# The first input products of a recurrence in float32, with the loads reordered

**Profiler page.** How to read it: one execution, slowest core, us unless ns; L and a number is a source line. 1 busy time by engine, 2 the same in 40 slices (tenths; PEclk the granted TensorE clock), 3 DMA queues, 4 the chain that set the end, 5 groups by cost and what they waited for, 6 DMA issues and landing times.

```text
span 386.8 us, 22308 instructions; the slowest of 8 cores (382.5 to 386.8 us)
## 1 busy us (share of the span) xinstructions
PE 349.1 (90%) x8918; PEld 332.8 (86%) x8918; DVE 306.2 (79%) x1778; ACT 212.7 (55%) x993; POOL 218.5 (56%) x409
## 2 busy tenths in 40 slices
PE   0679988999999999999999988899999998979896
PEld 0567877999999999999999888889899996979785
DVE  1568698769556899975578799999788989998884
ACT  4355566534665355456553754556555563775915
POOL 1666647812542276438733686668545664896750
PEclk9999999999999999999999999999999999998999
DMA  4997400001100100020002000020001000110003
GB/s 100 264 318 249 158 5 31 7 3 27 38 4 3 59 4 4 6 59 4 4 3 59 4 3 5 3 59 3 3 5 59 4 4 5 56 31 3 3 2 108
DMA packets 6822, 17.12 MB, mean 44 GB/s; under 512 B 1728, under 2 KB 3008, under 8 KB 6720
## 3 DMA queue, kind: packets, MB, share of 16 engines
q1 hardware_dynamic: 6544, 15.44, 13.4%
q10 hardware_dynamic: 144, 0.27, 0.2%
q0 software_dynamic: 32, 0.00, 0.0%
HBM read 14.62 MB, written 1.08 MB: 41 GB/s over the span
## 4 chain that ended last, share of the span: by engine, by line
PE 65%; DVE 22%; issue 5%; DMA 4%; ACT 2%; SPq 0%; DVEq 0%; ACTq 0%
PE rnn_bank L532 20%; PE hid_bank L532 19%; PE spike_bank L532 14%; PE y_bank L532 13%; DVE dve_bank L976 4%; DVE hid_lo L1073 4%; DMA rows<-big_w 3%; DVE dve_bank L1010 2%; DMA small<-small_w 1%; DVE h_split L1019 1%; DVE w_split L1044 1%; DVE minus_kept L1024 1%; DVE spikes L1013 1%; DVE conv L976 1%; DVE act_g L1053 1%
## 5 line engine op out<-in xcount | busy, mean ns | idle before, releaser
L532 PE MATMUL rnn_bank<-h_split,wh_split 128*128 128x40 f16 (+3 forms) x3060 | 132.0, 182 | 16.3 <-DVE h_split L1019 10.4
L532 PEld LDWEIGHTS rnn_bank<-h_split,wh_split 128*128 128x128 f16 x3060 | 110.1, 98 | 26.1 <-DVE h_split L1019 15.0
L532 PE MATMUL hid_bank<-stream_split,w_split 128*128 128x128 f16 (+1 forms) x1728 | 119.8, 214 | 2.4 <-DVE act_g L1053 2.4
L777 ACT ACTIVATE h_split<-rnn_bank 128x8 f16<-128x8 f32 x255 | 45.1, 177 | 137.1 <-PE rnn_bank L532 135.6
L532 PEld LDWEIGHTS hid_bank<-stream_split,w_split 128*128 128x128 f16 x1728 | 92.7, 98 | 2.7 <-DVE act_g L1053 2.5
L532 PE MATMUL spike_bank<-spikes,v_split 128*128 128x40 f16 (+3 forms) x2040 | 92.0, 180 | 2.6 <-DVE spikes L1013 1.5
L532 PE MATMUL y_bank<-hid_hi,w_split 128*128 128x128 f16 (+1 forms) x864 | 90.6, 214 | 1.6 <-DVE hid_lo L1073 0.8
L1010 DVE TENSOR_TENSOR dve_bank<-spike_bank,minus_kept 128x8 f32<-128x8 f32 x256 | 43.5, 170 | 53.5 <-PE spike_bank L532 51.0
L1190 POOL TENSOR_TENSOR hid<-hid,gates_all 128x256 f32<-128x256 f32 (+1 forms) x72 | 59.6, 830 | 37.1 <-ACT hid L807 22.6
L1201 POOL TENSOR_TENSOR tap_sum<-tap_sum,tap_product 128x128 f32<-128x128 f32 (+2 forms) x114 | 64.8, 580 | 26.4 <-ACT tap_product L830 26.2
L532 PE MATMUL y_bank<-hid_lo,w_split 128*128 128x128 f16 (+1 forms) x432 | 74.5, 214 | 0.0
(11 more groups left out here) (146 smaller groups left out, 437.1 us busy)
## 6 DMA issues: line engine op xcount, KB each, us to landing
rows<-big_w SPq DMA_DIRECT2D x14, 512.0 KB, 10.4
gates_all<-gates_scratch SPq DMA_DIRECT2D x7, 512.0 KB, 4.1
stream<-x_t SPq DMA_DIRECT2D x1, 896.0 KB, 16.5
small<-small_w SPq DMA_DIRECT2D x1, 772.0 KB, 6.1
small<-small_w SPq DMA_DIRECT2D x1, 571.0 KB, 13.1
gates_all<-gates_scratch SPq DMA_DIRECT2D x2, 256.0 KB, 3.3
out_t<-stream SPq DMA_DIRECT2D x2, 256.0 KB, 2.5
small<-small_w SPq DMA_DIRECT2D x1, 384.0 KB, 5.4
```

What stands on the lines that cost most here:

```text
L532: last = nc.tensor.matmul(out, w, v, start=first and j == 0, stop=j == len(pairs) - 1, skip_group_check=True)
L777: nc.scalar.activation(h_split[0][:, :, step(g + 1)], at, ACT.Tanh, scale=1.0 / W_SCALE).then_inc(h_hi_done, 1)
```

**Timings so far.**

- time, median of 3: 389.3 us (388.91 to 398.87)
- profiled execution: 388.83 us, span of its slowest core 386.8 us
- busy in the span: TensorE 349.1 us (90%), DVE 306.2 (79%), GpSimd 218.5 (56%), ScalarE 212.7 (55%)
- granted clock of the slowest core: 0.996 of full speed
- first loads, issue to landing: wx and x_first 384 KB 5.4 us; wh and cond 260 KB 5.6 us; spike part 772 KB 6.1 us; logs 0.5 KB 5.2 us
- TensorE busy from 0 to 10.3 us: 0.82 us

**Computes.**

```python
x = x + rnn(x, cond, Wx, Wh)          # h = tanh(x_t @ Wx.T + h @ Wh.T), 256 steps
x = x + spiking(x, W, V, alpha, cond) # u = a*(u-s) + (1-a)*(W x_t + s @ Vz); s = u > 1, 256 steps
x = x + moe(x, cond, ...)             # 2 shared and 8 routed experts, top 2 by sigmoid scores
x = x + ssm(x, cond, ...)             # 32 taps of conv, projections, scan over time, output product
```

**Change tried.** The first 32 steps' input products take wx and x as loaded, in float32: one pass in place of three, with x scaled by 64 ahead of it. The float16 halves of wx, which the later input products still need, are made in slots 1 (ScalarE, high) and 2 (DVE, low); before, DVE made both ahead of slot 0. ScalarE no longer makes the high half of the first x. SyncE issues the load of the spike part right behind that of wx; before, it waited for wx to land first. The load of `logs` is issued by ScalarE ahead of that of wh; before, by GpSimd.

```diff
+WX_AT = 1
+        x_scaled = sb("x_scaled", [P, KD, RNN_TOK])
         @block.sync
             sp.dma_start(small[:, 0:WH_FROM], small_w[:, 0:WH_FROM]).then_inc(wx_loaded, 16)
+            sp.dma_start(small[:, SPIKE_FROM:REST_FROM], small_w[:, SPIKE_FROM:REST_FROM]).then_inc(spike_loaded, 16)
             sp.wait_ge(wx_loaded, 16)
-            sp.dma_start(small[:, SPIKE_FROM:REST_FROM], small_w[:, SPIKE_FROM:REST_FROM]).then_inc(spike_loaded, 16)
             sp.dma_start(stream[:, :, PAD:PAD + RNN_TOK], x_t[:, :, 0:RNN_TOK]).then_inc(x_loaded, 16)
...
+            def first_inputs(q):
+                x = x_scaled.rearrange("p k (s q b) -> p k s q b", q=2, b=B)
+                out = ps_rnn[q].rearrange("p k (s b) -> p k s b", b=B)
+                for mt in range(KD):
+                    products(out[:, mt], [(wx[:, k, mt * P:(mt + 1) * P], x[:, k, :, q, :]) for k in range(KD)], first=mt == 0)
...
-            pe.wait_ge(wx_lo_done, 1)
-            pe.wait_ge(x_lo_done, 1)
-            rnn_inputs(0, 0)
+            pe.wait_ge(wx_loaded, 16)
+            pe.wait_ge(x_scaled_done, 1)
+            first_inputs(0)
             pe.wait_ge(rnn_ready, RNN_READY)
             for g in range(SLOTS):
                 if g < T - 1:
                     rnn_step(g)
-                for r in range(T // RNN_STEPS):
+                if g == 0:
+                    first_inputs(1)
+                for r in range(1, T // RNN_STEPS):
...
         @block.scalar
+            act.dma_start(logs[:], logs_w).then_inc(logs_loaded, 16)
             act.dma_start(small[:, WH_FROM:SPIKE_FROM], small_w[:, WH_FROM:SPIKE_FROM]).then_inc(wh_loaded, 16)
...
-            act.wait_ge(wx_loaded, 16)
-            nc.scalar.activation(stream_split[0][:, :, 0:RNN_TOK], x_first, ACT.Copy).then_inc(x_hi_done, 1)
...
+                if g == WX_AT:
+                    nc.scalar.activation(wx_split[0][:], wx, ACT.Copy, scale=W_SCALE).then_inc(wx_hi_done, 1)
...
         @block.vector
             dve.wait_ge(wx_loaded, 16)
-            nc.vector.tensor_scalar(wx_split[0][:], wx, W_SCALE, None, ALU.mult).then_inc(wx_hi_done, 1)
-            dve.wait_ge(wx_hi_done, 1)
-            nc.vector.scalar_tensor_tensor(wx_split[1][:], wx, W_SCALE, wx_split[0][:], ALU.mult, ALU.subtract).then_inc(wx_lo_done, 1)
-            dve.wait_ge(x_hi_done, 1)
-            nc.vector.tensor_tensor(stream_split[1][:, :, 0:RNN_TOK], x_first, stream_split[0][:, :, 0:RNN_TOK], ALU.subtract).then_inc(x_lo_done, 1)
+            nc.vector.tensor_scalar(x_scaled[:], x_first, W_SCALE, None, ALU.mult).then_inc(x_scaled_done, 1)
             dve.wait_ge(wh_loaded, 16)
...
+                if g == WX_AT + 1:
+                    dve.wait_ge(wx_hi_done, 1)
+                    nc.vector.scalar_tensor_tensor(wx_split[1][:], wx, W_SCALE, wx_split[0][:], ALU.mult, ALU.subtract).then_inc(wx_lo_done, 1)
...
         @block.gpsimd
-            pool.dma_start(logs[:], logs_w).then_inc(logs_loaded, 16)
```

More of the change, by code:

```diff
@@ L400, in build @@
         wx_lo_done, v_hi_done, v_lo_done = sem("wx_lo_done"), sem("v_hi_done"), sem("v_lo_done")
+        x_scaled_done = sem("x_scaled_done")
         u_scaled, v_scaled = sem("u_scaled"), sem("v_scaled")
@@ L691, in _ @@
                     rnn_step(g)
-                for r in range(T // RNN_STEPS):
+                if g == 0:
+                    first_inputs(1)
+                for r in range(1, T // RNN_STEPS):
                     for q in range(2):
                         if g == r * RNN_STEPS - 1 + q:
-                            pe.wait_ge(x_lo_done, r + 1)
+                            if r == 1 and q == 0:
+                                pe.wait_ge(wx_lo_done, 1)
+                            pe.wait_ge(x_lo_done, r)
                             wait(pe, x1_done, added_h(g))
@@ L1179, in _ @@
                     cols = slice(r * RNN_TOK, (r + 1) * RNN_TOK)
-                    pool.wait_ge(x_hi_done, r + 1)
+                    pool.wait_ge(x_hi_done, r)
                     nc.gpsimd.tensor_tensor(stream_split[1][:, :, cols], stream[:, :, in_stream(cols)], stream_split[0][:, :, cols], ALU.subtract).then_inc(x_lo_done, 1)
```

**Forecast.** The prediction took the first 20 us to be bound by loads, with two paths, big_w's load and the recurrence's start, both moving 2 to 3 us sooner: 389.3 - 2.5 = 386.8 us, range 385.2 to 388.8.

**Outcome.** The kernel now needs 0.68% more time.

The changed kernel takes 391.75 us (median of 5 runs, 390.9 to 393.16) against 389.3 us (median of 5 runs, 388.91 to 398.87): 1.0068 times the time before, with a 95% interval of 1.0048 to 1.0088. It is slower by 2.45 us; the forecast was 2.5 us faster. Timed once more, beside the kernel before, it stood at 1.0071 (1.0038 to 1.0103). Times are medians of all runs, but ratios leave out slow runs, in which some cores had a lower granted clock, so a ratio can differ a little from the quotient of two medians.

A forecast was written before the change was run, and what follows sets the result against it.

The forecast's parts named there:

- The spike part fills the hole in the DMA rate and big_w lands near 14.4: Loads, 5 to 9 us: 772 KB at 250 GB/s take about 3 us, so big_w's first stage lands near 14.4, not 17.37.
- The wait for big_w holds the recurrence up too, so both must come sooner: Slot 6: ScalarE leaves its second tanh at 16.33 and waits for big_w, landing at 17.37; loads and start must both improve.
- Step 0 waits for wh's split, which ScalarE reaches sooner: near 8.0: Start of the recurrence: logs lands earlier, so ScalarE splits wh sooner and step 0 runs near 8.0, not 10.28, 2.3 us sooner.
- the spike part could share the rate with a load: Strongest way to slower: wx and every later load land 3 us later, about 390.2 us; slower by over 2% had 0.03.
- Four float32 products at 0.29 us each, 1.16 us a set, done near 7.8: Before step 0: after one scaled copy by DVE, to about 6.6, four float32 products of 0.29 us end near 7.8.
- The splits in slots 1 and 2 cost 0.3 us: Slots 1 and 2: the splits of wx moved there give back about 0.3 us, so slot 6 is reached near 14.3.
- What the start gains, the rest keeps: After the start: both paths move by 2 to 3 us and the rest, a fixed order, should shift as a whole.

**Why the prediction was wrong.**

The main cause of the measured outcome: the load of wh lands late, because the spike part, 772 KB, is now issued ahead of it. ScalarE's 260 KB took 8.4 us to land in place of 5.6, on the cores that the pages show, and were issued 0.6 us later, behind `logs`; so step 0 began at 11.20 us and not at 10.28. With the reordered loads alone, and the products in float16 as before, wh landed as late and the time was 391.35 us, 1.0058 times before; the whole change measured 1.0068. With one line moved in the kernel before, so that wh alone is issued later (it landed 1.1 us later still than in the changed kernel), it was 1.0066. With the changed kernel's wh loaded ahead of the spike part, it was 1.0009 (0.9986 to 1.0033).

The Trainium skill, in "DMA: Bandwidth & Descriptors", section "Issuing engines are not separate DMA queues", says that transfers run on the same 16 DMA engines and interleave, whichever engine issues them. This case agrees that another engine's queue gives no engines of its own: SyncE's 772 KB held up ScalarE's 260 KB by 2.8 us. But the two didn't interleave evenly. In the first 6 us, 0.97 MB of SyncE's loads had moved and next to nothing of wh, which was issued 0.16 us behind the spike part.

Point by point:

- *The spike part fills the hole in the DMA rate and big_w lands near 14.4.* Right: 171 to 260 GB/s stand where 0 to 62 stood, and big_w's first stage landed at 13.45 (17.37 before).
- *The wait for big_w holds the recurrence up too, so both must come sooner.* That was so on the slowest core alone, the one whose page was read, with 1.06 us; the other seven cores of the kernel before didn't wait for it in slot 6. So less was to be had there than the page of the slowest core suggests.
- *Step 0 waits for wh's split, which ScalarE reaches sooner: near 8.0.* This is the step that failed. ScalarE was free at 6.73 us, and then waited 3.06 us for wh, which landed at 9.77. The prediction took it that wh would be there when ScalarE came. It did weigh that the spike part could share the rate with a load, but named wx as the victim; wx landed at 4.55 us, sooner than its 6.15 before. That was luck, and the other side of the same step: wh no longer moved beside wx. With wh issued later alone, wx also landed at 4.16 on the mean of the cores, in the kernel before at 5.50.
- *Four float32 products at 0.29 us each, 1.16 us a set, done near 7.8.* Mis-sized: a set took 1.94 us. That it still ended sooner, at 6.94, came from the early wx. The row that the size came from shows two matmul records for one product; it was read as two products. A float32 product of 128x64 is two records of about 0.24 us, and a set is eight.
- *The second set, in slot 0, was left out of the sum.* It takes 1.95 us in place of 0.80 and stands between steps 0 and 1: 1.15 us on the mean of the cores, in every kernel with float32 products. With wh loaded ahead of the spike part it eats the lead: step 0 begins 1.0 us sooner than before, step 1 0.1 us later, and the time is that of before within the measurement.
- *The splits in slots 1 and 2 cost 0.3 us.* They cost none: slots 1 to 6 took 4.09 us in the changed kernel, 4.14 before.
- *What the start gains, the rest keeps.* Right for the end, wrong in between. Of the 2.5 us by which step 1 was late, 1.1 was made up by slot 20, since TensorE had stopped without a wait in slots 12 and 18 of the kernel before (0.8 us on the mean of the cores) and didn't in the changed kernel. Between slots 50 and 82, 1.9 was lost again (0.8 by a second trace of either kernel); part of that is stalls of the same kind. From slot 82 to 254 the kernels are alike: 216.3 and 216.5 us before, 216.1 and 216.2 changed.

The float32 products by themselves, with the loads as before, measured 1.0045 (1.002 to 1.007), with most of the loss between slots 50 and 82. Whether they cost that much isn't shown: the kernel before, built and run again, stood at 1.0028, and with the products in place and wh loaded first the loss couldn't be measured. What loses time between those slots is open too: restoring the number of TensorE's instructions moved the stalls and didn't lower the time, and shrinking the loads of the gates beside them didn't either.

**What to carry to other kernels.**

A large load that is issued sooner can hold up a small one on another engine's queue, as 772 KB here held up 260 KB by 2.8 us: before moving a large one up, look which small one the first dependent step waits for, and issue that one ahead. The page is that of the slowest core; whether a wait on it stands on the other cores too is worth a look before it goes into a sum. A time for a product is best taken from records counted against the source, since one float32 product stands in the trace as two matmuls. And a second piece of work of the same kind that sits between two steps of a recurrence belongs in the sum as well as the first.

**What the hardware showed that was not expected.**

TensorE stops in the middle of a group of matmuls, with no wait that the profile shows. On core 3 of the changed kernel, between 60 and 110 us (us in total, times, longest us):

```profile
PE hid_bank L535 <- issue: 1.5, 1, 1.5
PE rnn_bank L535 <- issue: 0.7, 1, 0.7
PE spike_bank L535 <- issue: 0.6, 2, 0.3
```

The kernel before does it too: 0.8 us a core on the mean between 12 and 45 us, where the changed kernel doesn't. The DMA records hold loads of instructions beside those of the program, on the page of the changed kernel (packets, MB, share of the 16 DMA engines):

```profile
q8 instruction: 71, 1.16, 1.2%
```

That is 16 KB each. On this core one started at 101.26 us, just as a load of `gates_all` that ran from 97.63 to 101.38 ended, and was in at 102.17; TensorE, which had stopped after the fourth of twelve matmuls at 102.2, went on at 103.65. The Trainium skill, in "Runtime: NRT & Kernel Launch", section "Instruction fetch mechanics", has instructions fetched in blocks of 16 KiB by the sequencer's own DMA queue and calls the cost mostly hidden. The size agrees. Whether the cost was hidden no run here shows: the stalls took up to 1.5 us each and 1.0 to 1.4 us a core, but that they are waits for these blocks is only suggested by the times, and TensorE stood still for 1.5 us more after this block was in.
